# Graph-attention row tiles moved from a stage of their own into head 0 of the product-key attention

### What is the reference?

```python
def _L0_gnn_ref(h, adj, W, a):                  # h = layernorm(x)
    Wh = h @ W
    e = Wh @ a[:d_out] + (Wh @ a[d_out:]).T
    e = jnp.where(e > 0, e, ALPHA * e)          # leaky ReLU, ALPHA = 0.2
    attention = softmax(jnp.where(adj > 0, e, -9e15), axis=1)
    return elu(attention @ Wh)

# 8 heads; 16 of 16384 key/value rows are looked up per position and head
q = (x @ Wq).reshape(b, n, HEADS, DIM) * DIM ** (-0.5)
kv_scores, indices = _pk(x, Wq_pk, pk_keys)     # two top-16 lists, then top 16 of their sums
k = einsum('bnhk,bnhkd->bnhd', kv_scores, keys_table[ind])
v = einsum('bnhk,bnhkd->bnhd', kv_scores, values_table[ind])
out = softmax(causal(q @ k.T)) @ v              # per head
...
x = x + _L0_gnn_ref(layernorm(x), adj, W, a)
x = x + out.reshape(b, n, HEADS * DIM) @ Wo     # from layernorm(x)
```

### Which lines change?

The graph rows no longer form a stage. Rows 0 to 2 are done ahead, one after the other with the searches of tiles 0 and 1; row t + 3 is finished inside step t of head 0. At the end of step t VectorE does mask, scores and maximum of row t + 4, and ScalarE its exponential and then the first half (a ReLU) of the scores of row t + 5. Scores are now built as ReLU (ScalarE) and one VectorE operation; the ELU and the second norm are done row by row, with the square root as Ln and Exp on ScalarE. `Wq` and `Wo` are loaded head by head.

```diff
 # VectorE
+            def row_mask(r):
+                row = rows[r % 2]
+                dve.wait_ge(adj_loaded[r % 2], 32 * (r // 2 + 1))
+                step(v.tensor_scalar(row[:, 0:N], row[:, 0:N].bitcast(i32), 0.0, MASKED, ALU.is_le, ALU.mult))
+                dve.wait_ge(g_relu, r + 1)
+                m = step(v.scalar_tensor_tensor(graph_e[:, 0:N], wh2[:, 0:N], ALPHA / (1.0 - ALPHA), graph_e[:, 0:N], ...))
+                m = step(v.tensor_tensor_reduce(out=row[:, 0:N], in0=graph_e[:, 0:N], in1=row[:, 0:N], ...))
+                v.tensor_scalar(gneg[:, r % 2:r % 2 + 1], row[:, N:N + 1], ALPHA - 1.0, ...).then_inc(gneg_ready, 1)
+            def row_finish(r, between):
+                dve.wait_ge(h_exp, r + 1)
+                ...                                    # ELU, residual, bn_stats; a mix between each
+                v.bn_aggr(mv[:, r, :], stat6[:, r, :]).then_inc(var_ready, 1)
+                between(3)
+                dve.wait_ge(rstd_ready, r + 2)
+                normalize(r, hn2[:, r % 2, :]).then_inc(norm2_ready, 1)
 # VectorE, inside search(), step t: mix 0..11, largest() and the ranks stand ahead of this
                 mix(11)
+                finish()                               # row_finish(t + 3), with mix 12..15 between
                 need(ranks)
                 ...                                    # hot, part, rowi: rows_ready of tile t + 2
 # VectorE, end of step t
+                    if first and t + AHEAD + 1 < NT:
+                        row_mask(t + AHEAD + 1)
 # ScalarE
+            def row_weights(r):
+                act.wait_ge(gneg_ready, r + 1)
+                nc.scalar.activation(rows[r % 2][:, 0:N], rows[r % 2][:, 0:N], ACT.Exp, ...).then_inc(g_exp, 1)
+                if r + 1 < NT:
+                    row_relu(r + 1)                    # 128x3327, waits for gneg_ready of row r
+            def row_out(r):
+                for c in range(GC):                    # seven chunks
+                    ...
+                    copy(prT[:, n % 2, 0:w], psT[n % 2][:, 0:w]).then_inc(pT_ready, 1)
+                ...                                    # psO -> hrow, then Relu and Exp of it (h_exp)
 # ScalarE, step t of head 0
                         nc.scalar.activation(qT[:, :], ps_q, ACT.Copy, scale=SCALE).then_inc(q_ready, 1)
+                    if first and t + AHEAD < NT:
+                        row_out(t + AHEAD)
                     ...                                # copies of attend(t - 2), oS, exponentials of t - 1
+                    if first:
+                        weights(t + 2, q)
+                        if t + AHEAD < NT:
+                            deviations(t + AHEAD + 1, slice(t + AHEAD, t + AHEAD + 1))   # rstd_ready
+                            norm2_out(t + AHEAD)
+                        next_sims()
                     ...                                # keyT, srow, oT
+                    if first and t + AHEAD + 1 < NT:
+                        row_weights(t + AHEAD + 1)
 # TensorE, step t of head 0
+                    if first and t + AHEAD < NT:
+                        graph_row(t + AHEAD)           # waits for g_exp; transposes and multiplies
                     if there(-2):
                         attend(t - 2)
+                    if first and t + AHEAD < NT:
+                        turn_norm2(t + AHEAD)
```

More of the change, by code:

```diff
@@ L43, in gat_then_product_key_attention @@
     GC = -(-NT // C)
-    assert D == P and NK == P and PS == 2 and NT % 2 == 0 and NCH % 2 == 0 and NT >= 4 and GC % 2 == 1
+    GT = GC * NT
+    assert D == P and NK == P and PS == 2 and NT % 2 == 0 and NCH % 2 == 0 and NT >= 8 and GT % 2 == 0 and NP > N
     SPLIT = (REST // 16) * 16
@@ L126, in gat_then_product_key_attention @@
         oT = sb("oT", [P, P])
[L128 to L134, removed]
+        rows = [row0[:, :], pk[:, :, :, :].rearrange("p a b d -> p (a b d)")[:, 0:NP]]
+        wpk, kpk = pk[0:DK, 0, :, :], pk[0:DK, 1, :, :]
+        hTs = prT[:, :, 0:2 * P]
+        hn = prT[:, :, 2 * P:4 * P].rearrange("p b (q d) -> p b q d", d=D)
+        WTs, wa2 = oT, oS
+        graph_e = prow[:, 1, :]
         psS = [bank("psS0"), bank("psS1")]
@@ L201, in pairs @@
                     body(r * 2 + (start + k), (start + k) % 2)
[L203 to L209, removed]
         def every_head(eng, body):
@@ L229, in chunk0, with row_turn, tile_turn, turn_parity @@
             return chunk_at[t % NT] + (t // NT) * NCH
+        def row_turn(r, c):
+            return GC * r + c + (chunk_at[max(r - 5, 0)] if r >= AHEAD else 0)
+        def tile_turn(h, first, t, c):
+            if first:
+                return chunk_at[t] + GC * min(t + 6, NT) + c
+            return h * NCH + (GT + chunk0(t) + c)
+        def turn_parity(first, t, c):
+            return (tile_turn(0, True, t, c) if first else chunk0(t) + c) % 2
         assert (NCH + NT) % 2 == 0
@@ L261, in _ @@
[L261 to L270, removed]
@@ L271, in _, with load_adj @@
-            load_adj(NT - 2, 0, P)
-            sp.wait_ge(gneg_ready, NT)
-            load_adj(NT - 1, 1, REST)
+            def load_adj(r, count):
+                adjs = rows[r % 2].bitcast(i32)
+                sp.dma_start(adjs[0:SPLIT, 0:N], adj[r * P:r * P + SPLIT, :]).then_inc(adj_loaded[r % 2], 16)
+                sp.dma_start(adjs[SPLIT:count, 0:N], adj[r * P + SPLIT:r * P + count, :])\
+                    .then_inc(adj_loaded[r % 2], 16)
+            sp.dma_start(wpk, wqpkT.rearrange("s h k c -> k (s h) c")).then_inc(pk_loaded, 16)
@@ new lines, in _ @@
+            sp.dma_start(kpk, keysT.rearrange("s h k n -> k (s h) n")).then_inc(pk_loaded, 16)
+            load_adj(0, P)
+            sp.dma_start(wq_now[:, :], Wq[:, 0:D]).then_inc(wq_loaded, 16)
+            sp.dma_start(wo_now[:, :], Wo[0:D, :]).then_inc(wo_loaded, 16)
+            sp.wait_ge(simw_ready, H)
+            load_adj(1, P)
+            for r in range(2, NT):
+                sp.wait_ge(t_ps, row_turn(r - 2, GC - 1) + 1)
+                load_adj(r, P if r < full else REST)
+            for h in range(1, H):
+                sp.wait_ge(q_ps, h * NT)
+                sp.dma_start(wq_now[:, :], Wq[:, h * D:(h + 1) * D]).then_inc(wq_loaded, 16)
+                sp.wait_ge(y_ps, h * NT)
+                sp.dma_start(wo_now[:, :], Wo[h * D:(h + 1) * D, :]).then_inc(wo_loaded, 16)
@@ L275, in _ @@
             for t in range(NT):
-                rows = P if t < full else REST
                 sp.wait_ge(y_added, (H - 1) * NT + t + 1)
-                if rows == P:
-                    sp.dma_start(out[t * P:t * P + rows, :], xs[:, t, :]).then_inc(stored, 16)
+                if t < full:
+                    sp.dma_start(out[t * P:(t + 1) * P, :], xs[:, t, :]).then_inc(stored, 16)
                 else:
                     sp.dma_start(out[t * P:t * P + SPLIT, :], xs[0:SPLIT, t, :]).then_inc(stored, 16)
-                    sp.dma_start(out[t * P + SPLIT:N, :], xs[SPLIT:rows, t, :]).then_inc(stored, 16)
+                    sp.dma_start(out[t * P + SPLIT:N, :], xs[SPLIT:REST, t, :]).then_inc(stored, 16)
@@ L367, in _, with graph_row @@
             pe.wait_ge(wh2_ready, NT // 2 + 2)
-            def graph_row(i, q):
-                pe.wait_ge(gexp_ready, i + 3)
-                pe.wait_ge(g_out, i + 1)
+            def graph_row(r):
+                pe.wait_ge(g_exp, r + 1)
                 def turn(c):
-                    pe.wait_ge(g_pT, i * GC + (c + 1))
+                    n = row_turn(r, c)
+                    pe.wait_ge(pT_ready, n + 1)
                     for b in range(min(C, NT - C * c)):
[L379 to L384, removed]
+                        one = tr(psT[n % 2][:, b * P:(b + 1) * P],
+                                 rows[r % 2][:, (C * c + b) * P:(C * c + b + 1) * P], ident[:, :])
+                    one.then_inc(t_ps, 1)
@@ L385, in graph_row @@
                 turn(0)
                 for c in range(GC):
+                    n = row_turn(r, c)
                     if c + 1 < GC:
                         turn(c + 1)
-                    pe.wait_ge(g_pT, i * GC + (c + 3))
+                    if c == 0 and r >= 1:
+                        pe.wait_ge(h_ready, r)
+                    pe.wait_ge(pT_ready, n + 3)
                     for b in range(min(C, NT - C * c)):
                         j = C * c + b
-                        last = mm(psG[q][:, 0:D], prT[:, (q * GC + c) % 2, b * P:(b + 1) * P], Whx[:, j, 0:D],
-                                  start=(j == 0), stop=(j == NT - 1))
@@ L394, in graph_row @@
[L394 to L408, removed]
@@ L409, in _, with turn_norm2 @@
-            norm2_pair(1, 1)
-            pe.wait_ge(norm2T_ready, 4)
+                        one = mm(psO[:, 0:D], prT[:, n % 2, b * P:(b + 1) * P], Whx[:, j, 0:D],
+                                 start=(j == 0), stop=(j == NT - 1))
+                    one.then_inc(pv_done, 1)
+            def turn_norm2(r):
+                pe.wait_ge(norm2_ready, r + 1)
```

(152 more changed lines are left out.)

190 lines of the change are left out of this document (73 added, 117 removed).

### What does the profiler show before the change?

The page is one execution under the profiler, slowest core; times in us unless marked ns, Lnnn a source line. Parts: engine busy times, 40 slices in busy tenths (PEclk is TensorE's granted clock), DMA queues, the critical chain, the costliest instruction groups (busy, mean ns, idle before and its releaser), DMA issues.

```text
span 4607.3 us, 54735 instructions
## 1 busy us (share of the span) xinstructions
PE 2790.9 (61%) x14056; PEld 2084.5 (45%) x14056; DVE 3402.1 (74%) x12220; ACT 1770.9 (38%) x3962; POOL 3162.9 (69%) x3341
## 2 busy tenths in 40 slices
PE   5884356745676366744677356754577356754577
PEld 4773245533455244533455234533455234533455
DVE  5887777877777677876777677777777777777774
ACT  3653234522344234522344233532345224532344
POOL 0005777777777777777777777777777777777774
PEclk9996678966889578977789578966799578977789
DMA  4652333333333333333333333333333333333332
GB/s 112 159 148 64 105 105 105 105 105 105 105 106 106 105 105 106 106 106 105 105 105 106 105 105 106 106 106 105 105 105 106 105 106 106 106 106 108 108 108 68
DMA packets 172648, 489.84 MB, mean 106 GB/s; under 512 B 54797, under 2 KB 61579, under 8 KB 169003
## 3 DMA queue, kind: packets, MB, share of 16 engines
q0 software_dynamic: 159744, 436.42, 32.7%
q1 hardware_dynamic: 12586, 49.92, 4.3%
HBM read 484.42 MB, written 1.70 MB: 106 GB/s over the span
## 4 chain that ended last, share of the span: by engine, by line
POOL 58%; issue 21%; DVE 9%; PE 7%; DMA 3%; ACT 1%; POOLq 0%; SPq 0%; DVEq 0%; ACTq 0%
POOL gath L313 58%; DVE psV L947 3%; DMA gath<-in_kv_table,rowi 2%; DVE rneg L969 2%; PE psO L392 2%; PE psQ L392 2%; PE psT L379 1%; ACT prT L513 1%; DVE part L885 1%; PE psO L456 0%; DVE topi L826 0%; DVE simr L824 0%; DVE top L820 0%; PE psS L477 0%; DVE kvm L947 0%
## 5 line engine op out<-in xcount | busy, mean ns | idle before, releaser
L313 POOL DMA_INDIRECT gath<-in_kv_table,rowi x3328 | 3161.2, 950 | 1396.7 <-issue 997.6
L947 DVE SCALAR_TENSOR_TENSOR psV<-gath,wmix,psV 128x256 f32<-128x256 f32 x2912 | 1391.6, 478 | 678.3 <-DMA gath<-in_kv_table,rowi 660.2
L456 PE MATMUL psO<-val,prT 128*128 128x128 f32 x5616 | 995.7, 337 | 1124.8 <-ACT prT L513 1124.7
L456 PEld LDWEIGHTS psO<-val,prT 128*128 128x128 f32 x5616 | 903.8, 246 | 1194.4 <-ACT prT L513 1194.1
L477 PE MATMUL psS<-keyT,qT 128*128 128x512 f32 (+3 forms) x1568 | 825.1, 676 | 136.0 <-ACT keyT L513 136.0
L513 ACT ACTIVATE prT<-psT 128x512 f32<-128x512 f32 (+3 forms) x966 | 502.5, 547 | 571.2 <-PE psT L439 452.9
L513 ACT ACTIVATE srow<-psS 128x512 f32<-128x512 f32 (+3 forms) x784 | 426.9, 552 | 537.3 <-PE psS L477 448.7
L477 PEld LDWEIGHTS psS<-keyT,qT 128*128 128x128 f32 x1568 | 300.7, 221 | 577.8 <-issue 290.0
L439 PE MATMUL psT<-ident,prow 128*128 128x128 f32 x2808 | 474.5, 304 | 0.0
L591 ACT ACTIVATE fexp<-fin,fneg 128x16 f32<-128x16 f32 x208 | 63.9, 307 | 924.1 <-DVE fneg L857 923.9
L969 DVE TENSOR_REDUCE rneg<-srow 128x1 f32<-128x128 f32 (+12 forms) x208 | 403.8, 1941 | 12.8 <-ACT srow L513 12.8
(11 more groups left out here) (130 smaller groups left out, 3588.2 us busy)
## 6 DMA issues: line engine op xcount, KB each, us to landing
gath<-in_kv_table,rowi POOLq DMA_INDIRECT x3328, 2.7
gath<-in_adj SPq DMA_DIRECT2D x26, 1455.6 KB, 8.4
gath<-in_adj SPq DMA_DIRECT2D x25, 207.9 KB, 9.4
out_x<-xs SPq DMA_DIRECT2D x25, 64.0 KB
wpk<-in_wqpkT SPq DMA_DIRECT2D x1, 512.0 KB, 5.0
kpk<-in_keysT SPq DMA_DIRECT2D x1, 512.0 KB, 6.8
Wqs<-in_Wq SPq DMA_DIRECT2D x1, 512.0 KB, 19.7
Wos<-in_Wo SPq DMA_DIRECT2D x1, 512.0 KB, 20.6
```

Source lines behind the costliest of these rows:

```text
L313: pool.indirect_dma_start(gath[:, q, k, :], None, kv_table, bass.IndirectOffsetOnAxis(ap=rowi[:, q, k:k + 1], axis=0))\
L456: one = mm(psO[:, 0:D], prT[:, g % 2, b * P:(b + 1) * P], val[:, j, :], start=(j == 0), stop=(j == t % NT))
L947: one = v.scalar_tensor_tensor(dst, gath[:, q, k, :], wmix[:, q, k:k + 1], kv_sum, ALU.mult, ALU.add)
```

### What were the times without the change?

| quantity | value |
|---|---|
| median of three runs | 4600.67 us |
| profiled execution, its own time | 4609.11 us |
| its span | 4607.3 us |
| busy: TensorE matmul / VectorE / ScalarE / GpSimd | 2790.9 / 3402.1 / 1770.9 / 3162.9 us |
| chain that ended last: GpSimd / issue / VectorE / TensorE | 58 / 21 / 9 / 7% |
| graph stage: last score row of VectorE ends at | 355.0 us |
| VectorE's search of tile 0, alone, begins and ends at | 373.8 and 380.8 us |
| ScalarE's exponential of a tile in a head (L635), mean | 1727 ns |
| ScalarE's copy of a transposed 128x512 chunk, mean in the graph stage | 594 ns |

### What happened to the run time?

Change in run time: +2.2%.

The changed kernel takes 4702.35 us (median of four runs, 4701.55 to 4703.65), against 4600.56 us for the kernel before on the same chip. The ratio is 1.0219, with a 95% interval of 1.0202 to 1.0237: slower by 102 us, where 290 us slower had been forecast.

A forecast was written before the change was run, and what follows sets the result against it. Before, VectorE bound the graph stage and GpSimd a head's steps; merged, a loop through VectorE, ScalarE and TensorE. 147 + 990 (twenty-three 43 us steps) + 60 gives 1197 against 908, 290 us slower: 4885 us, 4760 to 5010.

The forecast's parts named there:

- Where the first step begins: Start of head 0, after only three graph rows ahead: about 147 us instead of 388.
- a step would not fall to VectorE's busy time of 26 us: Merged step of head 0: busy time alone gives about 26 us of VectorE, but the loop makes it longer.
- The forecast's way to the other side: Head 0: VectorE runs through without waits, 27 us a step, about 4520 us; faster by over 0.2% given 0.08.
- The links of the loop: Head 0 step: exponential, ReLU, row on TensorE, ELU, attend, output, tile's exponential, deviation, normalise, search, next mask and maximum.
- The length of the step: Merged step of head 0: 34 us at first, 47 at last, 41 in the mean at full clock, so 43.
- maximum to ELU: Row in the step: exponential 3.1 us, ReLU about as long, TensorE with copies about 11, ELU 1; 18.2 in all.
- attend, output, exponential of the tile, deviation: ScalarE's work before the deviation: attend of tile t - 2 some 6 us, output and exponential of t - 1 together 3.
- rest of search, mask, maximum: VectorE behind its wait for the deviation: 3 us of search and 9.5 of next mask and maximum.
- latencies on top: Latencies included in the sum of a head 0 step, 1.3 us.
- TensorE's clock on top: Head 0 step: TensorE busy half the time, clock before below 1.00, so 43 us instead of 41.
- end of head 0, 908 us: Kernel before: end of head 0 put at 908 us, against 1197 forecast after the change.
- the ring: Head 0: one row's maximum to the next closes a loop through VectorE, ScalarE and TensorE, 43 us a step.

### Why the prediction had the direction right and the size wrong

**The main cause of the 102 us.** The change takes out a stage in which rows overlapped and followed at 11 us, and puts them into a loop in which they don't. Head 0 reaches its first key 256 us earlier, but from tile 0 to tile 22 a step takes 36.2 us in the mean instead of 19.5, because within one step VectorE's maximum, ScalarE's exponential, TensorE's row and attend (the products of tile t - 2 with the values), ScalarE's deviation (the reciprocal deviation that the second norm needs) and VectorE's next mask wait for each other in a ring. The chain of waits of the changed kernel shows that ring piece by piece, and moving only VectorE's mask and maximum to an earlier place in its step took the time from 4702 to 4620 us, with the same work on every engine.

**Where the first step begins: right.** 147 us was forecast; VectorE's first sum of gathered rows is at 147.9 us.

**That a step would not fall to VectorE's busy time of 26 us: right.** In the changed kernel VectorE spent 137 us waiting for the ELU and 79 us for the deviation (23 and 22 waits from 155 to 960 us). The forecast's way to the other side, 27 us a step without waits, did not come.

**The links of the loop: right in kind and order.** Exponential, ReLU, row, ELU, attend, exponential of the tile, deviation, normalise, rest of the search, mask and maximum follow each other as forecast; only the attend's first transposes run beside the ELU.

**The length of the step: the step of the forecast that failed.** 43 us in the mean was forecast, 36.1 us lie between the maxima of rows 4 to 25. Twenty-three steps were to take 990 us; from VectorE's first sum at 147.9 us to the key of tile 22 at 970.0 us they took 822. That is 168 us of the 187 by which the forecast of the loss, 289 us before rounding, was too long. (The time it gave, 4885 us, is some 5 us less than the 4600.67 us before and this loss.) By parts, in the mean of those rows:

| part of the step | forecast | measured |
|---|---|---|
| maximum to ELU (exponential, ReLU, row, ELU) | 18.2 | 18.7 |
| attend, output, exponential of the tile, deviation | 9 | 6.1 |
| rest of search, mask, maximum | 12.5 | 11.3 |
| latencies on top | 1.3 | in the parts above |
| TensorE's clock on top | 2 | in the parts above |
| sum | 43 | 36.1 |

The term that was most mis-sized is the attend, 6 us in the forecast: from the ELU to the copy of the attend's output 3.7 us passed in the mean of rows 5 to 24. The 6 us came from TensorE's mean product and transpose over all heads, where the granted clock is 0.80; in the changed kernel the attend stands right behind a row of continuous work, with its first products at 1.13 us for eight records and its first transposes done while ScalarE still does the ELU. The clock was the next: 2 us were put on top for it, beside 11 us for the row at full clock. It did cost something. With TensorE kept busy in its gaps by products that nobody reads (granted clock 0.87 instead of 0.77 from 320 to 900 us) the kernel took 4665 instead of 4702 us. But this loss lies inside the 18.7 us from maximum to ELU, which the forecast's parts without a clock term, 18.2 us, had nearly covered. The rest of the 6.9 us is 1.3 us of latencies and 1.2 us of search, mask and maximum.

**What else was missed by size.** The kernel before was credited with too early an end of head 0, 908 us: the second norm of the last 22 rows stood ahead of VectorE's first step (at 415.8 us, not 388), and the key of tile 25 was turned at 918.9 us. That made the stage dearer by 11 us than assumed, in the change's favour. Another 11 us of the loss are given back after head 0.

**What the forecast did not see at all.** It took the ring for the only limit. Without VectorE's mask and maximum there is a second ring that is nearly as long, through ScalarE's and TensorE's work and 0.35 us of VectorE's normalise: with VectorE's mask early, ScalarE no longer waits for the maximum, and the step is still 32.5 us. Taking the attend out of VectorE's loop, by doing ScalarE's deviation ahead of it, removed 67 us of VectorE's waiting and only 8 us of time. With the mask early, leaving out most of ScalarE's ReLU (2.65 us a step) gave some 54 us more, and keeping TensorE busy gave 46 us more, 4574 us, 26 us below the kernel before. This second ring does not explain the miss, since it makes the changed kernel no slower than the first does; it is why moving VectorE's work alone left the change at 4620 us, 20 us above the kernel before.

### What carries over to other kernels?

When work is merged into the steps of another loop, don't add busy times: follow one item through the engines' program orders until it comes back to its start, and take the sum of that ring as the length of a step. Then take away the engine that seems to close the ring and add up what is left; if the second sum is close to the first, an early place for one operation gives only about the difference, which shows in the trace as the wait of the next engine in the ring (73 us here, 82 measured). And take the durations of a term from rows in the state it will run in: a mean over a whole kernel at a mixed clock made 6 us of a term that measured 3.7.

### What did the runs show of the hardware that was not expected?

GpSimd's gathers are held up by three of VectorE's wide operations. Two timelines of the changed kernel, GpSimd's and VectorE's (start us, us, engine, line, operation):

```profile
621.10 1.78 POOL L316 DMA_INDIRECT gath<-in_kv_table,rowi  x1 [12.33 <-DVE rowi L883]
623.18 3.23 POOL L316 DMA_INDIRECT gath<-in_kv_table,rowi  x1 [0.30 <-issue]
626.71 3.36 POOL L316 DMA_INDIRECT gath<-in_kv_table,rowi  x1 [0.30 <-issue]
630.38 0.95 POOL L316 DMA_INDIRECT gath<-in_kv_table,rowi  x1 [0.30 <-issue]
```

```profile
620.17 1.89 DVE L766 TENSOR_SCALAR pk<-pk 128x3327 f32<-128x3327 int32 x1
621.97 3.62 DVE L768 SCALAR_TENSOR_TENSOR prow<-wh,prow 128x3327 f32<-128x3327 f32 x1
625.62 3.62 DVE L771 CUSTOM_DVE_ANT_0 pk<-prow,pk 128x3327 f32<-128x3327 f32 x1
```

A gather takes 0.95 us, but the three issued beside mask, scores and maximum take 1.78, 3.23 and 3.36 us, and each ends 0.8 us after the VectorE operation beside it. Over the whole run the means are 1.80 us beside the mask (23 gathers), 3.12 beside the scores (25) and 3.35 beside the maximum (24). Not every wide operation does this: 337 gathers beside VectorE's maximum of a tile's scores (L963, a reduction of one input, 2.46 us in the mean) take 0.95 us. The delay is some 5.5 us of GpSimd in the step shown, by the starts of the gathers too: 2.08, 3.53 and 3.67 us from one to the next, 1.25 undisturbed. It costs nothing there, since GpSimd had stood idle 12.33 us for its list of rows and, from 155 to 960 us, no sum of VectorE's waited for a gather. The Trainium skill says in "SBUF — State Buffer", section "Who interferes with whom", that VectorE and GpSimd share a pair of ports, and that an operation of VectorE with two inputs in SBUF, or in a two-port mode, holds off a GpSimd instruction that reads SBUF for its whole length. The durations agree for scores and maximum, which have two inputs in SBUF each, if a gather, whose list of rows lies in SBUF, counts as reading it; the mask has one input, and whether it ran in a two-port mode no row here shows. In a kernel whose steps are set by GpSimd, the same placement of such VectorE operations would be expected to lengthen them; no run here tried it.
